# Token halves and expert pairs at the end of a two-layer kernel's first layer

## What was changed

The last six routed experts are worked as three pairs, each pair for token half 0 in the last head and for half 1 behind it. So the walk is in 34 units of equal size: 28 single experts, three pairs of half 0, three pairs of half 1. The sum of the 28 is copied from PSUM to `base` and added back for each half. The last head's output, SiLU, gain, statistics and normalization are then made by halves, half 0 beside the pairs of half 1. In the mixer half 0 of its first three products comes ahead of half 1's statistics. Mixer weights and the first three second-layer experts are split by GpSimd alone, into the space of `v`, once attention has read it. The bank of the router's logits and of the first products changes, and the first product of the second layer's experts waits for the logits' copy rather than for `mu`.

```diff
-FILLED = (" xx x", "xxxxx", "xxxxx", "xxx x", "xxx x", "xxx x", "xxx x", "xxx  ")
+FILLED = (" xx x", "xxx x", "xxx x", "xxx x", "xxx x", "xxx x", "xxx x", "xxx x")
+PAIRS = 3
+FULL0 = N0 - 2 * PAIRS
+UNITS0 = FULL0 + HALVES * PAIRS
-WARM_UP, WARM_NORM = 10, 14
+WARM_UP, WARM_NORM = 10, 6
...
+def unit(u):
+    if u < FULL0:
+        return [u], None
+    pair, n = (u - FULL0) % PAIRS, (u - FULL0) // PAIRS
+    return [FULL0 + 2 * pair, FULL0 + 2 * pair + 1], n
...
+    if kind == "mix" or (kind == "e1" and n < SHARED1 - 1):
+        ASIDE[p], aside = aside, aside + cols
...
 def hi_on_pool(p):
-    return BEGUN <= p < BETWEEN[0]
+    return BEGUN <= p <= BETWEEN[-1]
...
# TensorE
+            def z_first(u):
+                experts, n = unit(u)
+                wait_bank("z", u)
+                for i, e in enumerate(experts):
+                    wait_w(pe, "e0", e)
+                    to = bank("z", u) if n is None else by_chunk_of_half(bank("z", u))[:, i]
+                    tok = slice(0, T) if n is None else half(n)
+                    for k in range(KC):
+                        mm = product3(pe, to, w(w_hi, "e0", e, k * P), w(w_lo, "e0", e, k * P),
+                                      xn_hi[:, k, tok], xn_lo[:, k, tok], k == 0, k == KC - 1)
...
+                if u == FULL0:
+                    pe.wait_ge(acc_copied, KC)
...
             def z_second(e):
-                if e < LEAD1:
-                    pe.wait_ge(mv_ready if e else mu_ready, KC)
+                if e == 0:
+                    pe.wait_ge(log_out, 2)
+                elif e == 1:
+                    pe.wait_ge(mv_ready, KC)
...
             # mixer(), for n in range(HALVES)
                     for chunk in range(KC):
-                        mm = square_product(0, MIX_U, chunk, half(n))
+                        mm = square_product(acc_ps, MIX_U, chunk, half(n))
                         if n == HALVES - 1:
                             mm.then_inc(u_proj, 1)
-                router(1, rw1, E1, range(TT))
+                    if n == 0:
+                        mean_gain(1)
+                    wait_w(pe, "mix", MIX_V)
+                    for chunk in range(KC):
+                        mm = square_product(ring_ps[:, 2:4], MIX_V, chunk, half(n))
+                        if n == HALVES - 1:
+                            mm.then_inc(v_proj1, 1)
+                    if n == 0:
+                        variance(1)
+                    router(1, rw1, E1, range(n * TT // 2, (n + 1) * TT // 2))
+                    if n == 0:
+                        keep_warm(WARM_NORM)
...
-                wait_w(pe, "mix", MIX_V)
-                for chunk in range(KC):
-                    square_product(2, MIX_V, chunk, slice(0, T)).then_inc(v_proj1, 1)
...
             # behind the last head
-            fill(TAIL[0])
-            output(HKV - 1, 0)
-            fill(TAIL[1])
-            output(HKV - 1, 1)
-            out_first(N0 - 1)
-            layernorm()
+            fill_z(TAIL[0])
+            fill_out(TAIL[0])
+            output_half(0)
+            fill_z(TAIL[1])
+            mean_x(0)
+            mean_gain(0)
+            fill_out(TAIL[1])
+            variance(0)
+            fill_z(TAIL[2])
+            fill_out(TAIL[2])
+            output_half(1)
+            mean_x(1)
+            out_first(UNITS0 - 1)
             mixer()
...
# ScalarE, behind the last head
-            for e in TAIL:
-                square_first(e)
             act.preload_act_table_set("silu_and_others")
-            silu_acc(ex0)
+            square_first(TAIL[0])
+            silu_half(0)
             act.preload_act_table_set("natural_log_exp_and_others")
-            layernorm()
-            xn_high()
+            square_first(TAIL[1])
+            square_centred(0)
+            deviation(0)
+            act.preload_act_table_set("silu_and_others")
+            square_first(TAIL[2])
+            xn_high(0)
+            silu_half(1)
+            act.preload_act_table_set("natural_log_exp_and_others")
+            square_centred(1)
+            deviation(1)
+            xn_high(1)
             mixer()
             act.preload_act_table_set("silu_and_others")
-            for p in BETWEEN[2:]:
-                split_hi(p)
...
# VectorE, behind the last head
             gate_first(TAIL[0])
+            add_base(0)
             low_first(TAIL[0])
-            add_output(HKV - 1, 0)
+            add_output_half(0)
+            gain_half(0)
             gate_first(TAIL[1])
+            add_x(0)
+            centre(0)
             low_first(TAIL[1])
-            add_output(HKV - 1, 1)
-            residual_norm()
-            layernorm()
+            newton_first(0)
+            gate_first(TAIL[2])
+            newton_last(0)
+            low_first(TAIL[2])
+            xn_low(0)
+            add_output_half(1)
+            add_base(1)
+            gain_half(1)
+            add_x(1)
+            centre(1)
+            newton_first(1)
+            newton_last(1)
+            xn_low(1)
             mixer_first()
-            for p in BETWEEN[:2]:
-                split_lo(p)
```

More of the change, by code:

```diff
@@ L46, in fills, with fresh @@
     return [done + FILLED[h][:s].count("x") if FILLED[h][s] == "x" else None for s in range(SLOTS)]
-TAIL = range(sum(there.count("x") for there in FILLED), N0)
+TAIL = range(sum(there.count("x") for there in FILLED), UNITS0)
+def unit(u):
[3 more added lines that the diff above has]
+    return [FULL0 + 2 * pair, FULL0 + 2 * pair + 1], n
+def fresh(u):
+    experts, n = unit(u)
+    return [("e0", e, W_E0) for e in experts] if not n else []
 def in_order(h):
-    there = [[("e0", e, W_E0)] if e is not None else [] for e in fills(h)]
+    there = [fresh(u) if u is not None else [] for u in fills(h)]
     ahead = [("qk", h + 1, W_QK)] if h + 1 < HKV else []
     return there[:3] + [ahead] + there[3:]
-STEPS = [step for h in range(HKV) for step in in_order(h)] + [[("e0", e, W_E0)] for e in TAIL]
+STEPS = [step for h in range(HKV) for step in in_order(h)] + [fresh(u) for u in TAIL]
 OPENING = [("v", 0, VHALF), ("v", 1, VHALF), ("qk", 0, W_QK), ("v", 2, VHALF), ("v", 3, VHALF)]
@@ L66 @@
 RAW_SLOTS, W_SLOTS = 3, 6
+ASIDE, aside = {}, 0
+for p, (kind, n, cols) in enumerate(PIECES):
+    if kind == "mix" or (kind == "e1" and n < SHARED1 - 1):
+        ASIDE[p], aside = aside, aside + cols
+IN_RING = [p for p in range(len(PIECES)) if p not in ASIDE]
+SLOT = {p: n % W_SLOTS for n, p in enumerate(IN_RING)}
+BEFORE = {p: IN_RING[n - W_SLOTS] for n, p in enumerate(IN_RING) if n >= W_SLOTS}
 WC_SLOTS = 2
@@ L148, in lo_on_vector @@
 def lo_on_vector(p):
-    return p >= PIECE["e1", 0] and p % 2 == 1
+    return p > BETWEEN[-1] and p % 2 == 1
 def lo_count(p):
@@ L305, in score_bank, with w_piece, by_chunk_of_half, acc_half @@
             return score_ps[:, (h * NSCORE + n) % 2, 0:SCORE_AT[n + 1] - SCORE_AT[n]]
-        def w(t, kind, n, at, width=P):
-            return t[:, PIECE[kind, n] % W_SLOTS, at:at + width]
+        def w_piece(t, p):
+            width = PIECES[p][2]
+            if p in ASIDE:
+                home = (v_lo if t is w_lo else v_hi)[:, :, :].rearrange("p t d -> p (t d)")
+                return home[:, ASIDE[p]:ASIDE[p] + width]
+            return t[:, SLOT[p], 0:width]
+        def w(t, kind, n, at, width=P):
+            return w_piece(t, PIECE[kind, n])[:, at:at + width]
+        def by_chunk_of_half(flat):
+            return flat.rearrange("p (k t) -> p k t", k=KC)
+        def acc_half(n):
+            return (score_ps if n else acc_ps)[:, :, 0:TH]
         def v_bank(part, t):
@@ L351, in program @@
             "prod_ready prod_hi_ready prod_split conv_steps conv_begun mix_out")
[L352 removed]
+        acc_copied, acc_summed, silu_ready, x_summed, gained, x1_ready = sems("acc_copied acc_summed silu_ready x_summed gained x1_ready")
         x_out = [sem(f"x_out{k}") for k in range(KC)]
@@ L365, in __init__ @@
                 self.act_ready, self.h_hi_ready = sems("act_ready h_hi_ready", tag) if steps else (None, None)
-                self.g_loaded = [sem(f"gate_loaded{n}{tag}") for n in range(2)]
+                self.g_loaded = [sem(f"gate_loaded{n}{tag}") for n in range(2 if steps else 3)]
             def routed(self, e):
                 return e - self.first if self.first <= e < self.first + self.n_routed else None
-        ex0 = Experts(0, N0, FIRST0, E0, "e0", gates0, rt_stored0, e_gate0, False)
+        ex0 = Experts(0, UNITS0, FIRST0, E0, "e0", gates0, rt_stored0, e_gate0, False)
         ex1 = Experts(1, N1, FIRST1, E1, "e1", gates1, rt_stored1, e_gate1, True)
@@ L379, in program, with gate_slot @@
         block = ctx.enter_context(nc.Block())
+        def gate_slot(ex, n):
+            return 2 if ex is ex0 and n == E0 // 2 - 1 else n % 2
         def wait_w(engine, kind, n):
@@ L425, in load_gates @@
             def load_gates(ex, n):
-                after(sp, ex.gated, 2 * (n - 1) + (FIRST0 if ex is ex0 and n > 1 else 0))
```

(131 more changed lines are left out.)

78 lines of the change are left out of this document (39 added, 39 removed).

## The computation

```python
x = L0_attn_hidden_states                        # (8, 512, 256)
xn = _layernorm(x)
s = power_attention(xn, 8 kv heads, 16 q heads) @ Wc + bc
g = silu(_L0_ffn_ref(xn))                        # 32 routed experts (top 6) and 2 shared, relu(x)^2
x = x + s * g
xn = _layernorm(x)
s = _L1_attn_ref(xn)                             # the mixer: conv, u * gates, cumsum, times v * gates, @ Wu
g = silu(_L1_ffn_ref(xn))                        # 16 routed experts (top 4) and 4 shared, silu(a) * b
return x + s * g

# an expert of the first layer
h = jnp.square(jax.nn.relu(xf @ w1.T)) @ w2.T
acc = acc + g[:, None] * h
```

## Baseline

| what | before |
|---|---|
| median of 3 runs | 393.58 us (393.05 to 393.86) |
| the profiled execution's own time | 393.52 us |
| its span, slowest core | 391.8 us |
| TensorE (PE) busy | 365.3 us, 93% |
| VectorE (DVE) busy | 258.3 us, 66% |
| ScalarE (ACT) busy | 210.3 us, 54% |
| GpSimd (POOL) busy | 177.5 us, 45% |
| chain that ended last | PE 58%, DVE 19%, ACT 10%, DMA 6% |

### Profiler output for the unedited kernel

One profiled execution on the slowest core, in us unless ns is written; L12 is line 12 of the kernel. 1 busy time (PEld: TensorE's weight loads), 2 busy tenths in 40 slices (PEclk: granted clock), 3 DMA queues, 4 the chain that ended last, 5 costly groups with the idle time before them and its releaser, 6 DMA issues.

```text
span 391.8 us, 5107 instructions; the slowest of 8 cores (386.3 to 391.8 us)
## 1 busy us (share of the span) xinstructions
PE 365.3 (93%) x1711; PEld 298.3 (76%) x1711; DVE 258.3 (66%) x468; ACT 210.3 (54%) x386; POOL 177.5 (45%) x212
## 2 busy tenths in 40 slices
PE   5898798999999999999999999998999999999993
PEld 4685676887788787787787787787697777888882
DVE  4378866775766775775775875875669949454434
ACT  3447565564664664664664664653668434545431
POOL 2672449357237418319219219720013437645631
PEclk9689999999999999999999999999999999999999
DMA  5403416708715904704904805711002285778301
GB/s 156 107 3 101 109 55 148 160 2 226 194 23 146 180 10 103 206 1 97 202 12 132 174 5 110 195 46 41 0 2 80 61 214 172 143 194 147 108 2 54
DMA packets 17498, 40.38 MB, mean 103 GB/s; under 512 B 2528, under 2 KB 3264, under 8 KB 17472
## 3 DMA queue, kind: packets, MB, share of 16 engines
q1 hardware_dynamic: 17472, 40.05, 41.8%
HBM read 39.40 MB, written 0.64 MB: 102 GB/s over the span
## 4 chain that ended last, share of the span: by engine, by line
PE 58%; DVE 19%; ACT 10%; DMA 6%; issue 3%; POOL 3%; SPq 1%; DVEq 0%; POOLq 0%; ACTq 0%
PE ring_ps L133 12%; PE ring_ps L135 11%; PE ring_ps L134 11%; PE acc_ps L133 5%; PE acc_ps L134 4%; PE acc_ps L135 4%; DMA scratch<-gates 4%; PE one_ps L616 2%; PE one_ps L615 2%; DMA w_raw<-in_w_v 2%; POOL w_lo L1518 2%; DVE one_ps L1275 1%; DVE qk_lo L1254 1%; PE one_ps L133 1%; ACT scratch L908 1%
## 5 line engine op out<-in xcount | busy, mean ns | idle before, releaser
L1518 POOL TENSOR_TENSOR w_lo<-w_raw,w_hi 128x512 fp32r<-128x512 f32 (+2 forms) x65 | 88.9, 1373 | 45.1 <-ACT w_hi L840 41.7
L133 PE MATMUL ring_ps<-xn_hi,w_hi 128*128 128x512 f32 (+1 forms) x208 | 82.7, 398 | 5.6 <-DVE h_lo L1315 4.6
L134 PE MATMUL ring_ps<-xn_lo,w_hi 128*128 128x512 f32 (+1 forms) x208 | 80.7, 388 | 0.0
L135 PE MATMUL ring_ps<-xn_hi,w_lo 128*128 128x512 f32 (+1 forms) x208 | 80.6, 387 | 0.0
L1539 POOL TENSOR_SCALAR_AFFINE_SELECT scratch<-scratch 128x128 f32<-128x128 f32 x32 | 9.3, 293 | 96.3 <-ACT scratch L891 95.4
L133 PEld LDWEIGHTS ring_ps<-xn_hi,w_hi 128*128 128x128 f32 x208 | 39.4, 189 | 16.4 <-DVE h_lo L1315 7.9
L901 ACT ACTIVATE a_hi<-ring_ps 128x512 fp32r<-128x512 f32 (+2 forms) x48 | 25.2, 526 | 43.5 <-DVE ring_ps L1264 43.5
L135 PEld LDWEIGHTS ring_ps<-xn_hi,w_lo 128*128 128x128 f32 x208 | 39.4, 189 | 8.5
L134 PEld LDWEIGHTS ring_ps<-xn_lo,w_hi 128*128 128x128 f32 x208 | 39.4, 190 | 6.5
L1506 POOL CAST w_hi<-w_raw 128x512 fp32r<-128x512 f32 (+1 forms) x43 | 27.9, 649 | 19.9 <-PE acc_ps L135 8.1
L1264 DVE TENSOR_TENSOR ring_ps<-ring_ps,scratch 128x512 f32<-128x512 f32 (+2 forms) x48 | 27.5, 604 | 11.8 <-PE ring_ps L135 11.8
(11 more groups left out here) (234 smaller groups left out, 851.1 us busy)
## 6 DMA issues: line engine op xcount, KB each, us to landing
scratch<-gates SPq DMA_DIRECT2D x24, 512.0 KB, 6.9
w_raw<-in_w_e SPq DMA_DIRECT2D x34, 256.0 KB, 4.8
w_raw<-in_w_e SPq DMA_DIRECT2D x20, 384.0 KB, 4.6
w_raw<-in_w_qk SPq DMA_DIRECT2D x8, 384.0 KB, 4.2
wc_raw<-in_w_c SPq DMA_DIRECT2D x8, 256.0 KB, 4.0
scratch<-g_rows SPq DMA_DIRECT2D x7, 256.0 KB, 7.4
w_raw<-in_w_v SPq DMA_DIRECT2D x4, 256.0 KB, 4.5
w_raw<-in_w_mix SPq DMA_DIRECT2D x3, 256.0 KB, 6.6
```

Source lines behind the costliest of these rows:

```text
L133: pe.matmul(out, w_hi, x_hi, start=first, stop=False)
L134: pe.matmul(out, w_hi, x_lo, start=False, stop=False)
L135: return pe.matmul(out, w_lo, x_hi, start=False, stop=last)
L1518: ins = pool.tensor_tensor(w_lo[:, p % W_SLOTS, there], w_raw[:, p % RAW_SLOTS, there], w_hi[:, p % W_SLOTS, there].bitcast(F32), ALU.subt ...
```

## A guess before measuring

The prediction took TensorE to set the pace where the change acts, except in one stretch of waiting. Gains of about 4.1 us less costs of about 2.0 gave a net 2.1 us: 391.5 us, range 388.8 to 394.0.

## Measured

The kernel now needs 1.4% more time.

The changed kernel takes 399.05 us (median of 4 runs, 397.98 to 400.23) where the kernel before takes 393.47 (median of 4, 393.05 to 393.86): 1.0143 times, with a 95% interval of 1.0107 to 1.0178. It is 5.6 us slower; 391.5 was forecast.

What follows compares the result with a forecast made beforehand.

Steps and rivals of the forecast that it cites:

- The open stretch shortened by 3.1 us: Between the first layer's last expert product and the mixer's second half: 9.1 us instead of 12.2, only half 1's chain open.
- Statistics moved ahead of the last expert product, 1.7 us: Before the first layer's last expert product: eight statistics products move ahead of it, a cost of 1.7 us.
- Narrow products, 0.8 us: In the pairs and last outputs: 168 products of 256 columns replace 84 of 512, a cost of 0.8 us.
- The tail's new order costs 0.5 us and hides 1 us of old waits: In the tail: the new order costs perhaps 0.5 us of waits; the longer tail hides about 1 us of existing waits.
- Half 0's mixer products buy only waiting: In the mixer, paced by VectorE and ScalarE up to the output product: doing half 0's products early leaves its length unchanged.
- Gates 1 us sooner: At the gates TensorE waits for: weight splits on GpSimd and earlier weight loads bring them about 1 us sooner.
- The strongest way to the other side: Before the last pair product: 3 us more waiting for VectorE, ScalarE and GpSimd's splits gives 394.5 us; slower overall had 0.13.

## Looking back

### Why the prediction was wrong

The forecast was 391.5 us, a gain of 2.1; the kernel took 399.05, a loss of 5.6, outside the range. The main cause: the way from the first head to the mixer's second token half took 233.9 to 234.2 us on all cores, where it was 230.0 in the median and 231.4 at most: 4.1 us longer by the medians. TensorE starts that half 10.4 us after the last product of the first layer's experts instead of 12.2, but reaches that product 5.9 us later. The forecast's terms for this way come to a gain of 1.1 us (3.1 less 1.7, 0.8 and 0.5, plus 1.0); it lost 4.1. Of the 5.2 missed, 1.3 are in the first term below, 1.3 in the second and about 2.6 in the fourth.

- **The open stretch shortened by 3.1 us: too much, it was 1.8.** The forecast took 1.3 us off the remaining chain for statistics products moved forward (by its own price, eight at 2.60/12, it would be 1.7). Half 1 measured 10.4 us, which is the old half's 9.7 and the 0.7 for the saved sum, as estimated; nothing was won back. The sums of x had hardly been on the chain: before, too, they ran while VectorE still applied the gain, and ended 0.5 us after it.
- **Statistics moved ahead of the last expert product, 1.7 us: they took 3.0.** The forecast read the chain's row of twelve instructions in 2.60 us as the twelve products. Each product of the statistics is two instructions in the profile, 0.43 us for 256 columns, and that row held six. The eight that moved take 0.86, 0.67, 0.78 and 0.67 us for each two, by the distance of starts. They don't simply add up: with the four sums of x left out, 1.5 us of work, only 0.5 to 0.6 us were won, as TensorE then waited for ScalarE's squares.
- **Narrow products, 0.8 us.** By the pace right; with the last six experts' products halved in the old kernel alone, 0.3 us of 0.9 reached the mixer.
- **The tail's new order costs 0.5 us and hides 1 us of old waits: the failed step.** No wait was hidden: the 1.4 us before the last unit's first product came back as 1.2, before another product, with 0.4 more before half 0's variance. And the order of units in the heads, which the forecast took for free, was not: the second and the third head gave up products worth 5.5 us and the heads grew only 4.5 us shorter, as seven waits for an expert's low part, 4.5 us, stood where there had been five, 3.3 us. With the new places alone, no pairs and no halves, the old kernel took 1.0045 times its time (1.0031 to 1.0059) and the mixer's second half was ready 2.6 us later; 1.0 of these come from the heads, most of the rest from a wait at the last unit which the changed kernel avoids by its other order.
- **Half 0's mixer products buy only waiting: right, and not harmless.** From the second half's normalized x to the copy of the gates it takes 19.0 us before and 18.95 after where the clock holds. But the work done early left TensorE idle for 2.3 and 2.4 us, after the six dummy products and ahead of the second product of the second layer's experts. Behind these waits five of eight cores ran stretches at 1.2 GHz; a core with both lost 2.0 us. The forecast had no term for it. With the idle filled by dummy products the clock stayed at 2.4 GHz and all cores took 18.95 us, yet the kernel was 1.0113 times the old one (1.0095 to 1.0130), against 1.0143 and, on another chip, 1.0125 (1.0098 to 1.0152) unfilled: the clock is a second cause on single cores, its share of the median is not resolved. A product of 512 columns took 0.43 us in such a stretch, where 0.23 is normal. The Trainium skill (TensorE: Matmul & The Clock Gate, "What's actually happening") has the gate halve TensorE's clock when the engine has been idle; that pace agrees.
- **Gates 1 us sooner: not seen.** From their copy to the second gated expert the median is 14.4 us after and 14.6 before.
- **The strongest way to the other side**, 3 us more waiting before the last pair product for VectorE and ScalarE, priced at 394.5, did not come: TensorE waited 1.6 us in all between the last head's chain and that product, where it was 1.4. What came was more work of TensorE's own, and waits in the heads.

Of the 5.6 us, 4.1 are shown in the medians over the cores, and two more traces of the changed kernel, on two chips and one of them with the idle filled, have the same 234.0 us. The slowest core of the profiled execution lost 2.0 more in the mixer through its clock, gained 1.8 behind the gates' copy (the slowest core before was the longest of all there; the medians are 82.4 and 82.3), and began 1.9 later than its counterpart through the clock at the start, where the two kernels are alike. How much of the median's remaining 1.5 us is the mixer's clock and how much that draw stays open. The split of the 5.9 us ahead of the last expert product is read from the traces: 3.0 statistics, 1.0 heads, about 1.9 for narrow products (1.0 by their pace), 0.2 of waits and slower starts behind waits; only parts of it were tried alone.

### What to carry to other kernels

Overlapping a chain with work is paid for where the work comes from. Here the pairs that cover half 0's chain displaced products from heads where these had covered waits too, and halving a chain twice adds statistics, narrow products and additions ahead of the point that sets the time: count every instruction that moves across that point, not only what the shown chain has. And where an early start merely turns one engine's work into idle time in a later stage, look at that idle: 2.3 us of it was enough to lose the clock on some cores.

### What the runs showed of the hardware

- TensorE's clock fell to 1.2 GHz on some cores, not on all, after the same wait of 2.3 to 2.4 us; before, the longest wait in that part was 1.4 us, one core had 1.6 in the third head, and no core fell behind either. With dummy products in the waits no core fell.
- A plain fp32 product of 256 columns is two instructions in the profile and took 0.43 us; one of the split operands (fp32r) of the same width took 0.12.
- On the two chips of the experiments, neighbouring cores in pairs showed a granted clock of 0.81 for 5 to 15 us around 316 to 340 us, in kernels of either kind. The kernel before took 395.2 us there and 393.5 in the first runs, whose two traces have no such stretch. The Trainium skill (TensorE: Matmul & The Clock Gate, "Seeing it yourself") describes a peak-current limit at 13/16 of the clock, which is 0.81, for the whole die when several of its cores run dense matmuls, held while the load lasts. The level agrees. The rest differs here: it lasted only a small part of the dense work, and with the experts' new places alone cores 0 and 1 had it for 15 us and cores 2 and 3 not at all.
